# Routing of the first chunk of tokens moved from the experts' stage into the fusion stage

## The edit

Chunk 0 is routed within the fusion stage. Its product with Wm is put ahead of the fusion blocks of chunk 2, its logits ahead of the last block of chunk 2; of VectorE's steps, the shift and steps 0 to 4 stand at the end of chunk 2, steps 5 to 12 after the four additions of chunk 3, and step 13 after the statistics of chunk 3. The weights are turned ahead of the turn of chunk 3 and stored there. The experts' weights are loaded in the fusion stage, split by ScalarE in chunk 0 and by GpSimd after chunk 1's low parts. The rows of ones in `stack` come by a DMA from a small tile in place of a memset of 2x8192. The output bias is loaded and added to x under the blocks of chunk 0. Three of the nine routing tiles share memory with others.

```diff
@@ fusion stage
+            sp.dma_start(keep["w2"][:, :, :], io["w2"]).then_inc(ffn_in, 16)
+            sp.wait_ge(w_fused, 1)
+            sp.dma_start(w1f, io["w1"]).then_inc(ffn_in, 16)
+            sp.dma_start(wof, io["wo"].rearrange("(k p) f -> p k f", p=P)).then_inc(ffn_in, 16)
+            sp.wait_ge(route_read, 4)
+            sp.dma_start(io["gates"][0], gsb[:, :]).then_inc(gates_out, 16)
+            sp.wait_ge(gates_out, 16)
...
+                if n == 3:
+                    pool.wait_ge(ml_done, n + 1)
+                    pool.wait_ge(ffn_split, 2)
+                    pool.tensor_tensor(w1[64:97, :, :].rearrange("p e i -> p (e i)"), w1f[64:97, :],
+                                       w1[64:97, :, :].rearrange("p e i -> p (e i)"), ALU.subtract).then_inc(ffn_split, 1)
+                    pool.wait_ge(ffn_split, 3)
+                    pool.tensor_tensor(wol[:, :, :], wof, woh[:, :, :], ALU.subtract).then_inc(ffn_split, 1)
@@ VectorE
                     if b % BPC < KD and c + 1 < NC:
                         low_q(c + 1, b % BPC)
+                    if (c, b % BPC) == (2, 1):
+                        low_part(0)
+                        low_part(1)
+                    if c == 3:
+                        choose(*((5, 6), (7, 8), (9, 10), (11, 12))[b % BPC])
+                    if b % BPC == 2 and c >= 1:
+                        low_n(c - 1)
+                if c == 2:
+                    shift()
                 dve.wait_ge(z_added, (c + 1) * BPC)
                 ln.collect(dve, x1, c)
+                if c == 3:
+                    choose(13)
                 ln.apply(dve, x1, cn, c)
-                if c >= 1:
-                    low_n(c - 1)
+                if c == 2:
+                    choose(0, 1, 2, 3, 4)
+            keep_gates()
             low_n(NC - 1)
@@ ScalarE
-                ln.root(act, c)
+                if c == 0:
+                    act.wait_ge(ffn_in, 80)
+                    act.activation(w1[:, :, :].rearrange("p e i -> p (e i)"), w1f, ACT.Copy).then_inc(ffn_split, 1)
+                    act.activation(woh[:, :, :], wof, ACT.Copy).then_inc(ffn_split, 1)
+                if c == 2:
+                    for n in range(KD):
+                        act.wait_ge(route_ready, n + 1)
+                        route.high_part(act, n, banks[:, SM + n, :])
                 if c >= 1:
                     high_n(c - 1)
+                ln.root(act, c)
+                if c == 2:
+                    act.wait_ge(route_read, 3)
+                    route.exponent(act)
@@ TensorE
-                fuse(c)
+                if c == 2:
+                    pe.wait_ge(turn_n.low_done, KD)
+                    for n in range(KD):
+                        route.product(pe, n, banks[:, SM + n, :]).then_inc(route_ready, 1)
+                fuse(c, (0, 2))
                 if c >= 1:
                     turn_norm(c - 1)
+                fuse(c, (2, 3))
+                if c == 2:
+                    pe.wait_ge(route_read, KD)
+                    route.gate(pe, banks[:, SM, :]).then_inc(route_ready, 1)
+                fuse(c, (3, 4))
+            route.turn(pe, 0, banks[:, SM + 1, :]).then_inc(route_ready, 1)
             turn_norm(NC - 1)
@@ experts' stage: order
-    order += [("prod", 0), ("high", 0), ("prod", 1), ("high", 1), ("gate", 0), ("expd", 0)]
-    order += [("chain", (0, s)) for s in range(CHAIN)]
...
-        if j == 2:
-            order.append(("turn", 0))
@@ experts' stage: DMA queue
-            sp.dma_start(w1f, io["w1"]).then_inc(ffn_in, 16)
-            for dst, name in ((b2, "b2"), (sum_w, "sum_w")):
-                sp.dma_start(dst[:, :], io[name]).then_inc(ffn_in, 16)
-            sp.dma_start(w2[:, :, :], io["w2"]).then_inc(ffn_in, 16)
-            sp.dma_start(bias[:, :], io["bo"].partition_broadcast(P)).then_inc(ffn_in, 16)
-            sp.dma_start(wof, io["wo"].rearrange("(k p) f -> p k f", p=P)).then_inc(ffn_in, 16)
             stack_heads(0)
-            store_gates(0)
+            sp.wait_ge(ones_set, 1)
+            sp.dma_start(stack[96:W1ROWS, :, :, :].rearrange("p r h t -> p (r h) t").bitcast(F32),
+                         ones[:, :].bitcast(F32).unsqueeze(1).broadcast_to([W1ROWS - 96, 8 * KD, CH])).then_inc(rows_set, 16)
@@ experts' stage: GpSimd
-            for b in range(NB):
-                pool.tensor_tensor(x2[:, b, :], x2[:, b, :], bias[:, :], ALU.add).then_inc(x_added, 1)
...
+                if i == WS:
+                    pool.wait_ge(bias_in, 16)
+                if WS <= i < WS + NB:
+                    pool.tensor_tensor(x2[:, i - WS, :], x2[:, i - WS, :], bias[:, :], ALU.add).then_inc(x_added, 1)
@@ experts' stage: first block of a chunk
                     pe.wait_ge(stacked[c % 2], STACKED * (c // 2 + 1))
-                    pe.wait_ge(ffn_split, 4)
-                    pe.wait_ge(ones_set, 1)
+                    pe.wait_ge(rows_set, 16)
```

More of the change, by code:

```diff
@@ L1110, in _, with __init__, product, gate @@
             attend(NB - 1)
+class Routing:
+    def __init__(self, ph, keep, first):
+        self.keep, self.first = keep, first
+        self.row, self.col = keep["row"], keep["col"]
+        self.indices = keep["iota"][:, :].unsqueeze(1).broadcast_to([P, G, NE])
+        self.th_done, self.expd_done, self.chain_s, self.weighed = (
+            ph.sem("route_" + n) for n in ("th_done", "expd_done", "chain", "weighed"))
+    def product(self, pe, n, out):
+        k, own = n % KD, tokens(n // KD)
+        feat = slice(k * P, (k + 1) * P)
+        wh, wl, nh, nl = (self.keep[name] for name in ("wmh", "wml", "nh", "nl"))
+        return split_product(pe, out, [(wh[:, j, feat], wl[:, j, feat], nh[:, j, own], nl[:, j, own]) for j in range(KD)])
+    def gate(self, pe, out):
+        half = FH * NE // 2
+        th, tl, gh, gl = (self.keep[name] for name in ("th", "tl", "gh", "gl"))
+        for b in range(BPC):
+            for k in range(KD):
+                tok, column = slice(b * P, (b + 1) * P), b * P + k * half
+                last = split_product(pe, out[:, column:column + half], [(th[:, k, tok], tl[:, k, tok], gh[:, :], gl[:, :])])
+        return last
+    def turn(self, pe, c, out):
+        pe.wait_ge(self.weighed, c - self.first + 1)
+        for b in range(BPC):
+            last = pe.transpose(out[:, b * P:(b + 1) * P], self.row["wgt"][:, b * FH:(b + 1) * FH, :].rearrange("p h e -> p (h e)"),
+                                self.keep["ident"][:, :])
+        return last
+    def high_part(self, act, n, src):
+        k = n % KD
+        act.activation(self.keep["th"][:, k, :], src, ACT.Identity, bias=self.keep["bcol"][:, k:k + 1]).then_inc(self.th_done, 1)
+    def exponent(self, act):
+        act.activation(self.row["expd"][:, :, :], self.row["shifted"][:, :, :], ACT.Exp).then_inc(self.expd_done, 1)
+    def low_part(self, dve, n, src):
+        dve.wait_ge(self.th_done, n - self.first * KD + 1)
+        k = n % KD
+        return dve.scalar_tensor_tensor(out=self.keep["tl"][:, k, :], in0=src, scalar=self.keep["bcol"][:, k:k + 1],
+                                        in1=self.keep["th"][:, k, :], op0=ALU.add, op1=ALU.subtract)
+    def group(self, name):
+        return self.col[name][:, :]
+    def spread(self, name):
+        return self.col[name][:, :].unsqueeze(2).broadcast_to([P, G, NE])
+    def whole(self, name):
+        return self.row[name][:, :, :]
+    def shift(self, dve, chain, src):
+        gates = src.rearrange("p (g e) -> p g e", e=NE)
+        chain.link(dve.tensor_reduce(self.group("max"), gates, AX.X, ALU.max))
+        return dve.tensor_tensor(self.whole("shifted"), gates, self.spread("max"), ALU.subtract)
+    def choose(self, dve, chain, c, s):
+        whole, group, spread = self.whole, self.group, self.spread
+        if s == 0:
+            chain.then(dve.scalar_tensor_tensor(out=whole("cand"), in0=whole("shifted"), scalar=0.0, in1=self.indices,
+                                                op0=ALU.is_equal, op1=ALU.mult))
+            return
+        chain.wait()
+        if s == 1 or s == 7:
+            chain.then(dve.tensor_reduce(group("pick"), whole("cand"), AX.X, ALU.max))
+        elif s == 2:
+            chain.then(dve.tensor_tensor(whole("first"), whole("cand"), spread("pick"), ALU.is_equal))
+        elif s == 3:
+            chain.then(dve.scalar_tensor_tensor(out=whole("rest"), in0=whole("first"), scalar=NEGBIG, in1=whole("shifted"),
+                                                op0=ALU.mult, op1=ALU.add))
+        elif s == 4:
+            chain.then(dve.tensor_reduce(group("top"), whole("rest"), AX.X, ALU.max))
+        elif s == 5:
+            chain.then(dve.tensor_tensor(whole("eq"), whole("rest"), spread("top"), ALU.is_equal))
+        elif s == 6:
+            chain.then(dve.tensor_tensor(whole("cand"), whole("eq"), self.indices, ALU.mult))
+        elif s == 8:
+            chain.then(dve.tensor_tensor(whole("second"), whole("cand"), spread("pick"), ALU.is_equal))
```

(95 more changed lines are left out.)

53 lines of the change are left out of this document (7 added, 46 removed).

## What the kernel has to compute

```python
# fusion: z = [c, c2q, c*c2q, c*q2c] @ W_l.T + b_l ; x = x + z
h = layernorm(x) @ Wm + bm
t = h.reshape(tokens * 8, 32)
logits = t @ expert_emb                      # 32 x 16
w = softmax(logits); topw, topi = top_k(w, 2)
hmid = gelu(einsum('td,edi->tei', t, W1) + b1)      # all 16 experts
eo = einsum('tei,eio->teo', hmid, W2) + b2
comb = (take(eo, topi) * topw).sum(axis=1)
x = x + comb.reshape(tokens, 256) @ Wo + bo
```

## Baseline

| what | value |
|---|---|
| time of the profiled execution | 1192.41 us |
| its span | 1190.3 us |
| TensorE busy with matmuls | 1073.5 us, 90% |
| VectorE busy | 773.6 us, 65% |
| ScalarE busy | 681.7 us, 57% |
| GpSimd busy | 256.2 us, 22% |
| mean granted TensorE clock | 0.929 |
| Gelu of one block (L1569) | 1027 ns, 256 times |
| DMA of `stack`, `wide`: issue to landing | 4.6 us (median) |
| two fusion matmuls (L1699, 256 columns), start to start, at 807 us | 0.12 us |
| two Wm matmuls (L1699, 512 columns), start to start | 0.43 us at 819 us, 0.23 us at 821 us |

### Profiler output for the unedited kernel

The page is one execution under the profiler, slowest core; times in us unless marked ns, Lnnn a source line. Parts: engine busy times, 40 slices in busy tenths (PEclk is TensorE's granted clock), DMA queues, the critical chain, the costliest instruction groups (busy, mean ns, idle before and its releaser), DMA issues. The chain is left out here.

```text
span 1190.3 us, 18311 instructions
## 1 busy us (share of the span) xinstructions
PE 1073.5 (90%) x6617; PEld 620.2 (52%) x6617; DVE 773.6 (65%) x1755; ACT 681.7 (57%) x831; POOL 256.2 (22%) x301
## 2 busy tenths in 40 slices
PE   6889999999999999876799999795599999999997
PEld 4554443443444344346699999694344444444443
DVE  5669899888888887518666565474546455464443
ACT  4641367667776777655233333232377878778873
POOL 0001010010110113520600000222634334334343
PEclk9976699999999999878899999797699999989998
DMA  3000000000000110020100000004356555556442
GB/s 108 1 14 1 1 1 1 2 1 2 1 2 24 50 58 2 3 67 1 47 0 0 0 0 0 11 1 103 80 131 143 117 114 142 123 115 153 107 107 71
DMA packets 24571, 56.71 MB, mean 48 GB/s; under 512 B 4942, under 2 KB 15822, under 8 KB 20302
## 3 DMA queue, kind: packets, MB, share of 16 engines
q1 hardware_dynamic: 24496, 55.74, 19.3%
HBM read 46.02 MB, written 3.15 MB: 41 GB/s over the span
## 5 line engine op out<-in xcount | busy, mean ns | idle before, releaser
L738 ACT ACTIVATE att_prob<-att_banks 128x1024 f32<-128x1024 f32 (+3 forms) x320 | 270.8, 897 | 164.9 <-PE att_banks L696 163.9
L1569 ACT ACTIVATE ffn_hid<-ffn_banks 128x1024 f32<-128x1024 f32 x256 | 244.2, 1027 | 76.8 <-PE ffn_banks L1522 76.8
L764 DVE TENSOR_REDUCE att_pmax<-att_banks 128x1 f32<-128x512 f32 x384 | 242.5, 684 | 27.1 <-PE att_banks L674 26.1
L674 PE MATMUL att_banks<-keep_kst,keep_qst 62*128 62x512 f32 (+3 forms) x640 | 218.1, 480 | 11.5 <-DVE att_pmax L768 3.8
L674 PEld LDWEIGHTS att_banks<-keep_kst,keep_qst 62*128 62x128 f32 x640 | 101.8, 197 | 178.3 <-DVE att_pmax L764 107.1
L1522 PE MATMUL ffn_banks<-ffn_stack,keep_w 98*128 98x512 f32 x512 | 160.1, 433 | 21.5 <-issue 10.8
L1667 DVE SCALAR_TENSOR_TENSOR keep_v<-ffn_banks,keep_b,keep_attn 128x512 f32<-128x512 f32 x128 | 95.9, 750 | 126.6 <-PE ffn_banks L1530 112.0
L1487 POOL TENSOR_TENSOR keep_v<-keep_v 128x512 f32<-128x512 f32 x96 | 129.0, 1344 | 197.4 <-DVE keep_v L1667 193.7
L710 PE MATMUL att_banks<-att_prob,keep_vh 128*32 128x512 f32 (+3 forms) x1280 | 154.3, 557 | 0.4 <-ACT att_osb L746 0.4
L696 PE MATMUL att_banks<-keep_qst,keep_kst 64*128 64x512 f32 (+3 forms) x640 | 148.4, 406 | 5.7 <-ACT att_prob L738 5.1
L1522 PEld LDWEIGHTS ffn_banks<-ffn_stack,keep_w 98*128 98x128 f32 x512 | 90.0, 196 | 115.7 <-ACT ffn_hid L1569 84.2
(11 more groups left out here) (226 smaller groups left out, 1518.4 us busy)
## 6 DMA issues: line engine op xcount, KB each, us to landing
keep_attn<-scratch_gates SPq DMA_DIRECT2D x128, 256.0 KB, 4.6
ffn_stack<-ffn_th SPq DMA_DIRECT2D x32, 128.0 KB, 4.6
keep_attn<-in_x SPq DMA_DIRECT2D x4, 512.0 KB, 7.5
keep_x<-in_x SPq DMA_DIRECT2D x1, 2048.0 KB, 8.5
ffn_stack<-ffn_tl SPq DMA_DIRECT2D x16, 128.0 KB, 5.4
out<-keep_x SPq DMA_DIRECT2D x4, 512.0 KB, 6.3
keep_wf<-in_ctx SPq DMA_DIRECT2D x1, 1664.0 KB, 7.8
keep_qT<-in_ctxT SPq DMA_DIRECT2D x1, 1602.0 KB, 6.6
```

Source lines behind the costliest of these rows:

```text
L674: return pe.matmul(banks[:, bank, 0:width], qst[qc][rows, at(query(g, h, qb * P), P)], kst[c][rows, at(key(g, h, 0), width)], start=True, ...
L738: act.activation(prob[:, k % plan.SLOTS, heads, off:CH], banks[:, 2 * pair:2 * pair + 2, off:CH], ACT.Exp, scale=SCALE).then_inc(exp_done, 1)
L764: return dve.tensor_reduce(out, banks[:, bank, 0:width], AX.X, ALU.max)
L1569: act.activation(hid[:, first:first + len(own), :], banks[:, A + UB * (j % AS):A + UB * (j % AS) + len(own), :], ACT.Gelu).then_inc(gelu_d ...
```

## On the chip

The edit hardly moved the run time (-0.26%).

The changed kernel took 1189.66 us against 1192.58 us before (medians of 20 executions each, in the runs made together). The ratio is 0.9974 with a 95% interval of 0.9962 to 0.9986: 3.1 us less (1.7 to 4.5) by the ratio, 2.9 by the medians, where 6.3 us were forecast. The forecast time counted from the median of the first three executions, 1189.58 us. The two profiled executions do not show the gain: 1192.37 us and 1192.41 us. At VectorE's step L800 in the attention stage, whose code did not change, the changed kernel's is already 3.7 us late (508.10 us against 504.42). So stretches are compared, each from an event of its own trace.

A forecast was written before the change was run, and what follows sets the result against it. A serial chain, no engine, bound the start of the experts' stage; in fusion, TensorE bound chunk 2 and VectorE would limit chunk 3. Terms: 19.3 - 1.5 - 11.5 = 6.3 us less, giving 1183.2 us, range 1176 to 1188.

The forecast's parts named there:

- the saving: Whole kernel: gain at the experts' stage less the later loss and the fusion stage's cost, 6.3 us less.
- the cost of the fusion stage: Fusion stage: routing chunk 0 there lengthens chunks 2 and 3 and the tail, 11.5 us in all.
- The gain: Start of the experts' stage: only DMA issues precede the first blocks, so the first weighing comes 19.3 us sooner.
- A loss of 1.5 us behind the first weighing: Experts' stage: about 1.5 us of the gain lost, as the waiting TensorE had two blocks more in store before.
- Chunk 1 of the fusion stage: Fusion stage, chunk 1: no term in the predicted sum, so no cost.
- a way to a slower kernel: Fusion chunks: VectorE steps, ScalarE's weight wait and GpSimd's split stall each; 9 us more, about 1192 us.
- Chunk 2: Fusion stage, chunk 2: bound by TensorE; routing's matmuls at the high clock add 5.3 us.
- Chunk 3: Fusion stage, chunk 3: VectorE becomes the limit; about 15.9 us between last additions instead of 10.4, 5.5 us more.
- Tail: End of the fusion stage: steps 11 to 13, the gates' copy and their store cost 0.7 us net.
- the band that had 0.15: Whole kernel: changed time within 0.3% of the time before, chance 0.15.

## Review

### Why the prediction was right in direction and wrong in size

Main cause of the measured outcome: routing chunk 0 in the fusion stage takes 19.7 us off the start of the experts' stage (first weighing 19.6 us into it instead of 39.3), and lengthens the fusion stage by 19.4 us (65.3 instead of 45.9, from its first addition to the experts' first DMA; 19.1 and 18.5 us in a second trace of the changed kernel). The two nearly cancel, and the kernel ends 3.1 us earlier (ratio 0.9974, 0.9962 to 0.9986). Of the 19.4 us, 7.3 are no part of the routing's own work: 3.6 in chunk 1 (of chunks 0 to 3, of 512 tokens each) come from a split of the experts' weights by GpSimd that stops VectorE, and 3.7 in chunk 2 from a wait of 0.8 us ahead of the routing's logits (the gate) and a low TensorE clock behind it. With both taken out, by moving the split and the parts that the gate waits for, those two chunks were 7.3 us shorter and the whole fusion stage 6.7 us (58.5; its chunk 0 happened to be 0.9 us longer).

The forecast was 1183.2 us and the changed kernel took 1189.66. About 3 us of that distance is the base: the forecast subtracted from 1189.58 us, the median of three executions, where twenty gave 1192.58. The other 3 us are the saving, 6.3 us forecast and 3.1 measured: the cost of the fusion stage was forecast as 11.5 us and was 19.4, and part of this was made up by a loss that did not come. The traces add up to the same: 19.7 - 19.4 + 2.1 is 2.4 us, and in the second trace of the changed kernel 19.1 - 18.5 + 2.3 is 2.9.

Step by step:

- The gain, forecast as 19.3 us with the first blocks 14 us and the first weighing 20 us into the stage: measured 12.8, 19.6 and 19.7 us. The path was right; the size holds in part because two errors offset each other, as the blocks began 1.2 us earlier and the weighing came 6.8 us behind them instead of 6.2. It also has a part that the forecast did not see: in the kernel before, GpSimd's split and bias additions stretched five steps of the serial VectorE chain by about 5.9 us, one of them from 0.69 to 4.52 us. What moving that split alone would have given the kernel before was not run.
- A loss of 1.5 us behind the first weighing, because TensorE used to have two blocks in store: it did not come. From there to the end the kernel took 334.2 us before and 332.1 us after. Before, TensorE had waited 3.93 us for that weighing, and worked on at 1.2 GHz for part of the next microseconds: its next six first products took 2.75 us, against 1.52 us in the changed kernel, which does not wait there. That is 1.2 of the 2.1 us. The rest is a loss of 0.8 us beside the moved bias additions, which the forecast left out and no run tested alone, and 1.9 us won in blocks whose code did not change, at a granted clock of 0.96 instead of 0.93, which with one trace of the kernel before can't be told from chance.
- Chunk 1 of the fusion stage, where the prediction counted no cost: 4.5 us. This step failed. The prediction named GpSimd's 4.5 us split only as one part of a way to a slower kernel and put it at nothing in the sum, though in the kernel before the same split had already held a VectorE step for 4.52 us. The split ran from 780.01 to 784.60 us beside the normalization of chunk 0, and a second subtraction to 785.95. VectorE's step on 128x4 elements took 2.30 us instead of 0.17, the four that apply the normalization 1.95 instead of 1.38, TensorE waited 1.85 us for the result and then ran at half clock to 790.6. With the split alone moved behind GpSimd's last low parts, to 799.89 us, chunk 1 fell from 13.98 to 10.34 us and the kernel to 1186.09 us (ratio 0.9950). With the turn (transposes on TensorE) of chunk 0 moved to the end of chunk 1 instead, chunk 1 kept 13.5 us, as the additions themselves were held back, and the kernel took 1195.48 us. So it is the contention and not the turn's place. In one of four traces with this wait the clock did not fall behind it, and chunk 1 took 12.4 us: 2.1 us of the 3.6 are the delay, 1.5 the clock.
- That contention agrees with the Trainium skill, page "SBUF — State Buffer", section "SBUF: two separate sides": it calls the port pair that VectorE and GpSimd share an exclusive lock held for the whole instruction. The trace shows VectorE's step ending at 784.63 us, 0.03 us after GpSimd's. Two VectorE steps with an operand in PSUM took their usual 1.28 us beside the same split when it was moved late.
- Chunk 2, forecast as 5.3 us more, all at the high clock (its own figures add up to 5.4): 9.0 us. The term of the work was right; that TensorE would neither wait nor lose its clock there failed. The gate waited 0.77 us for the low part of the routing's product, since ScalarE made the high parts, from which the low ones come, only after those of chunk 3; some 2 us later the granted clock fell from 1.00 to 0.50, for about 7 us. With high and low parts made earlier, the wait was gone, the chunk cost 5.4 us more than before (15.79 against 10.40) and the kernel took 1186.84 us (ratio 0.9960), and 1186.67 us in a second run. The fall of the clock is tied to the wait by count, not by law: it stood in three of four traces with the wait (7, 7 and 3.4 us long) and in none of three without. What decides it in a given execution stays open.
- Chunk 3, forecast as 5.5 us more because VectorE's chain becomes the limit: 6.1 us, and 5.8 where both faults were mended. Right in the main: VectorE worked without a pause but for 1.39 us ahead of the third addition, where it waited for TensorE, which ran at half clock from about 822 to 828 us behind a wait of 2.8 us. The forecast gave its sum of 15.9 us for this chunk without the parts, so it can't be said which was short. Tail, forecast as 0.7 us: 0.6. Right.
- With both faults mended the fusion stage cost 12.6 us instead of the 11.5 forecast (0.9 of the difference in chunk 1, where a turn now stands), and the kernel took 1182.68 us (ratio 0.9925, 0.9903 to 0.9946).

The chance of 0.77 for over 0.3% faster was too high; the gain was 0.26%, in the band that had 0.15. Each term of the cost was counted at its best, with no wait between engines and no low clock, although the kernel before had both nearby: TensorE waited 4.1 us behind the blocks of chunk 3, and its clock was 0.50 at 768 to 772 us.

### What to carry to other kernels

When work moves into a stage that is bound by one engine, its own time is not the whole account (here about 12 of 19.4 us): look for each wait that the new dependences bring to that engine, for here a wait of 0.8 us went with up to 2.9 us of low clock behind it, and one of 1.9 us with 1.5. In this kernel it paid to make what a moved step needs one block earlier (2.5 to 2.8 us), and to put a long GpSimd operation on SBUF where VectorE reads PSUM or is idle (3.6 us in the chunk). Before GpSimd work is moved, read what it does to VectorE where it stands: the trace of the kernel before had a VectorE step of 4.52 us beside the same split, where its neighbours took 0.69. A gain at one end should be set against the whole length of the stage that pays, from first to last event, in both traces.

### What the runs showed of the hardware

- A GpSimd `tensor_tensor` of 33x2048 elements (4.59 us) stretched a VectorE `tensor_scalar` of 128x4 to 2.30 us, where it takes 0.17 us, but not the batch-norm steps ahead of it (L137, 0.36 us for four), which ran during it. In the kernel before, a VectorE `tensor_tensor` of 128x512 with both inputs in SBUF took 4.52 us beside it instead of 0.69, and a `tensor_reduce` of the same size beside GpSimd's bias additions its usual 0.69.
- The granted clock can fall to 0.50 some 2 to 3 us after a wait of only 0.77 us, with TensorE busy in between: in three of four traces, for 3.4 to 7 us, at a cost of 1.8 to 2.9 us in the chunk. The same matmuls without the wait kept 1.00 in three traces of three. Behind a wait of 1.86 us in chunk 1 the clock fell in three traces and stayed up in one.
